# Merging four rows of edges instead of two in a graph network's first layer

### Which function is being tuned?

```python
# layer 0: gather by dst, weigh, sum by src, multiply by W
gathered = x[dst] * edge_weight[:, None]
pre = segment_sum(gathered, src, 8192)
x = layernorm(x + pre @ W.T)
# layer 1: gather by src, tensor product with 9 edge attributes, sum by dst
summand = tensor_product(x[src], edge_attr_9, [w0, w1, w2, w3, w4])
x = layernorm(x + segment_sum(summand, dst, 8192) / sqrt(10))
```

### What does the change do?

Four partitions are merged where two were. After the row sort come the first exchange (partitions at distance one), eight cleaning stages, two further exchanges, and the four final stages that were there. A tile's one-hot matrix has 196 columns where it had 360, and the accumulator of a part is one bank where it was three. Five tiles of a group are fetched on TensorE and three gathered, with seven products per fetched tile where there were four. The gathers have 24 buffers and may run five groups ahead (16 buffers and four groups before). In setup ScalarE, not GpSimd, clears `acc`, and `layer1_tables` is called at the start of the second layer, not in setup. Semaphores that only order an engine's queue become one, `g.turn`.

```diff
-WIN0 = 360
-BANKS = 3
+WIN0 = 196
+BANK = 512
+CLEANEST = 8
-FETCHED = (0, 2, 4, 6)
-GATHERS = (1, 3, 5, 7)
+FETCHED = (0, 1, 3, 4, 6)
+GATHERS = (2, 5, 7)
-FEATS = 16
+FEATS = 24
+AHEAD = 5
-SPAN = 160
+SPAN = 288
-PAIRS = P // 2
+MERGED = 4
+QUADS = P // MERGED
...
@@ setup
-            nc.gpsimd.memset(g.acc[:], 0.0)
...
+            link(nc.vector.tensor_copy(lanes[:, 3, :], pb[:, 0, 2:4]))
+            link(nc.vector.tensor_tensor(lanes[:, 0, 0:1], lanes[:, 2, 0:1], lanes[:, 3, 0:1], ALU.min))
+            link(nc.vector.tensor_tensor(lanes[:, 0, 1:2], lanes[:, 2, 1:2], lanes[:, 3, 1:2], ALU.max))
+            dve.sem_inc(lanes_made, 1)
+            dve.wait_ge(lanes_mirrored, 2)
...
-            layer1_tables(dve)
+            dve.wait_ge(weights_in, 16 * 12)
...
+            nc.scalar.memzero(g.acc[:]).then_inc(acc_zero, 1)
...
@@ first_edges
+    cleans = [(d, d) for d in (n // 2 >> i for i in range(n.bit_length())) if d >= CLEANEST]
     blocks = [(d, d) for d in (n // 2, n // 4, n // 8, P)]
+    merges = stages + cleans + blocks
...
+                if s == n_clean:
+                    for m in (2, 3):
+                        landed = (0, 0, 96, 128)[m]
+                        dve.wait_ge(far_keys_in, landed)
+                        nc.vector.scalar_tensor_tensor(swap[:], far_keys[:], -1.0, g.keys[:], ALU.mult,
+                                                       ALU.is_lt).then_inc(compared, 1)
+                        dve.wait_ge(compared, s + m)
+                        nc.vector.scalar_tensor_tensor(g.keys[:], far_keys[:], -1.0, g.keys[:], ALU.mult,
+                                                       ALU.min).then_inc(keys_merged, 1)
+                        dve.wait_ge(keys_merged, 2 * m - 1)
+                        if m == 2:
+                            nc.vector.tensor_scalar(g.keys[:], g.keys[:], g.cst[:, C_SIGN:C_SIGN + 1], None,
+                                                    ALU.mult).then_inc(keys_merged, 1)
+                        dve.wait_ge(far_w_in, landed)
+                        nc.vector.copy_predicated(g.w_row[:], swap[:], far_w[:]).then_inc(merged, 1)
...
-                nc.vector.tensor_scalar(near_hot[z][:], place[z][:], wanted, None, ALU.is_equal).then_inc(near_made, 1)
+                nc.vector.tensor_scalar(near_hot[z][0], place[z], wanted[0], None, ALU.is_equal)
+                nc.vector.tensor_scalar(near_hot[z][1], place[z], wanted[1], None, ALU.is_equal).then_inc(near_made, 1)
...
-                                pool.wait_ge(summed, k * 2 + (SUMMED0 - 2 * (FEATS // NG) + 2))
+                                pool.wait_ge(summed, k + (SUMMED0 - AHEAD + 1))
...
-                    for part in range(3):
-                        nc.tensor.matmul(to, near_hot[z][:, m * P:(m + 1) * P], x_near[:, a, part, :],
-                                         start=(part == 0), stop=False)
+                    for c in range(2):
+                        for part in range(3):
+                            nc.tensor.matmul(to, near_hot[z][c][:, m * P:(m + 1) * P], x_near[:, a, 3 * c + part, :],
+                                             start=(c == 0 and part == 0), stop=False)
                     last = nc.tensor.matmul(to, rest_hot[z][:, m * P:(m + 1) * P], x_rest[:, a, :], start=False,
                                             stop=True)
...
-                    made = nc.tensor.matmul(pre[:, s, bass.ds(places[i], WIN0)], rows, hot_of[(j % 2) * GROUP + i],
+                    made = nc.tensor.matmul(pre[:, s % 2, bass.ds(places[i], WIN0)], rows, hot_of[(j % 2) * GROUP + i],
...
@@ layer1
         @block.vector
         def _(dve):
+            def layer1_tables(dve):
...
+            layer1_tables(dve)
             nc.vector.memset(zero_bf[:], 0.0).then_inc(zero_made, 1)
```

More of the change, by code:

```diff
@@ L66 @@
 KEY_BIT = 30
-PAIRS = P // 2
-X_PAIRS = [c for c in range(PAIRS) if c % GROUP in FETCHED]
+MERGED = 4
+QUADS = P // MERGED
+TURNS = 3
+X_QUADS = [c for c in range(QUADS) if c % GROUP in FETCHED]
 WIN = 16
@@ L80 @@
 C_SWAP = C_TURN + P
-C_ROW = C_SWAP + P
+C_SWAP2 = C_SWAP + P
+C_ROW = C_SWAP2 + P
 C_UPPER = C_ROW + 1
 C_SIGN = C_UPPER + 1
-C_PLACE = C_SIGN + 1
-C_WANTED = C_PLACE + 2
-C_ALL = C_WANTED + 2
+C_FLIP = C_SIGN + 1
+C_PLACE = C_FLIP + 1
+C_WANTED = C_PLACE + 3
+C_ALL = C_WANTED + 3
 def wigner_121():
@@ L129, in constants @@
     c[:, C_SIGN] = 1.0 - 2.0 * (lane % 2)
[L130 to L134, removed]
+    c[:, C_FLIP] = np.array([1.0, -1.0, -1.0, 1.0])[lane % MERGED]
+    spare = lane < 3 * REST
+    for k in range(2):
+        c[:, C_PLACE + k] = k * P + lane
+        c[:, C_WANTED + k] = k * P + lane - CENTER
+    c[:, C_PLACE + 2] = np.where(spare, 2 * P + lane % REST, 2 * P)
+    c[:, C_WANTED + 2] = np.where(spare, 2 * P + lane % REST - CENTER, -1000)
     return c.astype(np.float32)
@@ L166, in gnn_kernel @@
         g.mix = sb("mix", [P, NA, D], F32)
+        g.tile_start = sb("tile_start", [P, g.TN], F32)
+        g.w_scalar = sb("w_scalar", [P, MUL], F32)
+        g.w_vec = [sb(f"w_vec{i}", [P, MUL], F32) for i in range(2)]
         g.dst_rel = g.dst_col
@@ L269, in _ @@
             w0, w1, w2, w3, w4 = [w.rearrange("u v w -> (u v) w") for w in w_tp]
-            loads = [(w_scalar, w0, w3), (w_vec[0], w1, w2), (w_vec[1], w1, w4)]
+            loads = [(g.w_scalar, w0, w3), (g.w_vec[0], w1, w2), (g.w_vec[1], w1, w4)]
             for to, from_scalars, from_vectors in loads:
@@ L292, in link @@
                 dve.wait_ge(dve_step, steps[0])
[L294 to L341, removed]
@@ L445, in _ @@
             pe.wait_ge(lanes_made, 1)
+            nc.tensor.matmul(pb[:, 0, 2:4], g.cst[:, C_SWAP2:C_SWAP2 + P], lanes[:, 2, :], start=True,
+                             stop=True).then_inc(lanes_mirrored, 1)
+            pe.wait_ge(lanes_made, 2)
             nc.tensor.matmul(pb[:, 0, 0:2], g.cst[:, C_SWAP:C_SWAP + P], lanes[:, 0, :], start=True,
@@ L503, in first_edges @@
     PS = g.SRC_PASSES
[L504 to L509, removed]
+    L = MERGED
+    GROUPS = QUADS // GROUP
+    NF, NG = len(FETCHED), len(GATHERS)
+    BATCHES = len(X_QUADS) // STAGED
+    COLS = QUADS + TURNS - 1
+    OFFS = P + L
+    PER = L * GROUPS
     short = [(RUNS * p, RUNS * k) for p, k in comparators(n // RUNS)]
@@ L530, in first_edges @@
         dst_f, from_lower = swap[:].bitcast(F32), far_keys
[L531 to L536, removed]
+        w_tab = sb("w_tab", [P, L * R * COLS], F32)
+        src_tab = sb("src_tab", [P, L * R * COLS], F32)
+        id_tab = sb("id_tab", [P, L * R * COLS], I32)
+        w_of = [sb(f"w_of{z}", [P, QUADS], F32) for z in range(2)]
+        src_of = [sb(f"src_of{z}", [P, QUADS], F32) for z in range(2)]
+        id_of = [sb(f"id_of{z}", [P, QUADS], I32) for z in range(2)]
         pos = sb("pos", [P, n], BF16)
@@ L556, in first_edges @@
-        rest_far = sb("rest_far", [P, NF * P], BF16)
-        rest_hot = [sb(f"rest_hot{i}", [P, NF * P], BF16) for i in range(2)]
-        msg = [sb(f"msg{i}", [P, NF, D], F32) for i in range(2)]
+        iota = [dst_f[:, k * WIN0:(k + 1) * WIN0] for k in range(3)]
+        node = sb("node", [P, 3, QUADS], I32)
+        x_near = sb("x_near", [P, len(X_QUADS), 6, D], BF16)
+        x_rest = sb("x_rest", [P, len(X_QUADS), D], BF16)
+        spare = [half for buf in (far_w, far_keys) for half in (buf[:].bitcast(BF16),)]
@@ L569, in first_edges @@
+        place_b = ctx.enter_context(nc.psum_tensor("place_b", [P, 2 * BANK], F32))
+        got = ctx.enter_context(nc.psum_tensor("got", [P, 2 * BANK], F32))
+        pre = ctx.enter_context(nc.psum_tensor("l0_pre", [P, 2, BANK], F32))
+        lefts = [place_b[:, 0:BANK], got[:, 0:BANK], got[:, BANK:2 * BANK]]
         w_saved = sem("w_saved")
@@ L627, in group_no, with part_no @@
         def group_no(wd, ws, t, s, j):
-            return (wd * PS + ws) * (R * PER) + t * PER + (s * HALF + j)
+            return (wd * PS + ws) * (R * PER) + t * PER + (s * GROUPS + j)
+        def part_no(wd, ws, t, s):
+            return (wd * PS + ws) * (R * L) + t * L + s
         def like(buf, p, k):
@@ L649, in _ @@
             sp.wait_ge(high_moved, n_sort)
-            for side in range(2):
-                sp.dma_start(g.keys[side:P:2, :], far_keys[1 - side:P:2, :]).then_inc(far_keys_in, 16)
+            for v in range(2):
+                sp.dma_start(g.keys[v:P:2, :], far_keys[1 - v:P:2, :]).then_inc(far_keys_in, 16)
             sp.wait_ge(w_moved, 2 * n_sort)
-            for side in range(2):
-                sp.dma_start(g.w_row[side:P:2, :], far_w[1 - side:P:2, :]).then_inc(far_w_in, 16)
+            for v in range(2):
+                sp.dma_start(g.w_row[v:P:2, :], far_w[1 - v:P:2, :]).then_inc(far_w_in, 16)
+            sp.wait_ge(low_made, n_clean)
+            sp.wait_ge(high_moved, n_clean)
+            for v in range(L):
+                sp.dma_start(far_keys[v:P:L, :], g.keys[3 - v:P:L, :]).then_inc(far_keys_in, 16)
+            sp.wait_ge(w_moved, 2 * n_clean)
```

(162 more changed lines are left out.)

263 lines of the change are left out of this document (122 added, 141 removed).

### What does the profiler show before the change?

One profiled execution on the slowest core, in us unless ns is written; L12 is line 12 of the kernel. 1 busy time (PEld: TensorE's weight loads), 2 busy tenths in 40 slices (PEclk: granted clock), 3 DMA queues, 4 the chain that ended last, 5 costly groups with the idle time before them and its releaser, 6 DMA issues. The chain is left out here.

```text
span 4777.0 us, 70528 instructions
## 1 busy us (share of the span) xinstructions
PE 3697.3 (77%) x17795; PEld 2641.1 (55%) x17796; DVE 2248.5 (47%) x4407; ACT 1124.0 (24%) x1890; POOL 3114.3 (65%) x3160
## 2 busy tenths in 40 slices
PE   1210999999999999987777777777777777777775
PEld 1000666666666666665555555555555555555554
DVE  8999555555555555562333333333333333333334
ACT  2442333333333333341011111111111111111102
POOL 3300666666666666637777777777777777777773
PEclk6555999999999999986777777777777777777776
DMA  1000111111111111122222222222222222222223
GB/s 44 17 5 18 43 42 42 42 42 42 42 42 42 42 42 42 43 86 59 56 56 56 56 56 56 56 56 56 56 56 56 56 56 56 56 56 56 56 56 97
DMA packets 115386, 238.26 MB, mean 50 GB/s; under 512 B 54001, under 2 KB 54145, under 8 KB 114705
## 3 DMA queue, kind: packets, MB, share of 16 engines
q0 software_dynamic: 100784, 208.87, 16.9%
q1 hardware_dynamic: 9954, 20.54, 1.4%
q10 hardware_dynamic: 4608, 8.39, 0.5%
HBM read 227.09 MB, written 8.40 MB: 49 GB/s over the span
## 5 line engine op out<-in xcount | busy, mean ns | idle before, releaser
L1375 POOL DMA_INDIRECT feat<-x,ids x2048 | 1933.2, 944 | 636.5 <-issue 572.2
L989 POOL DMA_INDIRECT l_feat<-in_x,id_of x1024 | 1081.6, 1056 | 724.7 <-PE l_pre L1093 255.7
L1439 PE MATMUL quad<-attr_hot,feat 128*128 128x144 f32 x4096 | 987.2, 359 | 417.8 <-DMA feat<-x,ids 412.7
L1481 DVE TENSOR_TENSOR group<-group,quad 128x504 f32 (+1 forms) x512 | 348.1, 680 | 1685.4 <-PE quad L1439 1685.4
L1439 PEld LDWEIGHTS quad<-attr_hot,feat 128*128 128x128 f32 x4096 | 658.9, 215 | 741.6 <-issue 714.8
L1446 PE MATMUL mixed<-group,mix 128*128 128x192 f32 x2304 | 696.4, 489 | 130.6 <-DVE group L1481 130.6
L1446 PEld LDWEIGHTS mixed<-group,mix 128*128 128x128 f32 x2304 | 654.3, 307 | 175.0 <-DVE group L1481 175.0
L1399 ACT CAST ids<-src_col 128x8 int32 x256 | 50.5, 197 | 2288.9 <-DMA feat<-x,ids 2288.9
L894 DVE TENSOR_SCALAR near_hot<-place,cst 128x512 bf16<-128x512 bf16 x256 | 91.0, 356 | 664.4 <-ACT place L725 661.8
L725 ACT CAST place<-place_b 128x512 bf16<-128x512 f32 x256 | 149.8, 585 | 947.7 <-PE place_b L1050 947.7
L1467 DVE TENSOR_TENSOR attr_hot<-hot,attr_t 128x1152 f32<-128x1152 f32 x256 | 346.7, 1354 | 45.9 <-DVE hot L1461 24.1
(11 more groups left out here) (235 smaller groups left out, 3978.6 us busy)
## 6 DMA issues: line engine op xcount, KB each, us to landing
feat<-x,ids POOLq DMA_INDIRECT x2048, 2.5
l_feat<-in_x,id_of POOLq DMA_INDIRECT x1024, 2.6
attr_in<-in_edge_attr SPq DMA_DIRECT2D x129, 72.0 KB
norm_x<-in_x SPq DMA_DIRECT2D x16, 256.0 KB, 2.8
x<-norm_z ACTq DMA_DIRECT2D x16, 256.0 KB, 2.4
norm_x<-x SPq DMA_DIRECT2D x16, 256.0 KB, 2.7
out<-norm_z ACTq DMA_DIRECT2D x16, 256.0 KB, 2.4
l_feat<-in_x,node POOLq DMA_INDIRECT x64, 2.6
```

Of the source, the lines that this page charges most:

```text
L989: pool.indirect_dma_start(feat[:, slot, :], None, x, bass.IndirectOffsetOnAxis(ap=id_of[s][:, c:c + 1], axis=0)).then_inc(feat_in[slot], 16)
L1375: pool.indirect_dma_start(feat[:, t, :], None, x1, bass.IndirectOffsetOnAxis(ap=ids[t // H][:, t % H:t % H + 1], axis=0),).then_inc(feat_i ...
L1439: nc.tensor.matmul(bank[:, :, bass.ds(off, WIN)], feat[:, t, :], attr_hot[t // H][:, t % H, :, :], start=False, stop=(t % Q == Q - 1), ski ...
L1481: nc.vector.tensor_tensor(to, to, quad[:, q, 0:NA * QUAD_WIN].rearrange("p (m n) -> p m n", m=NA), ALU.add).then_inc(quad_added, 1)
```

### How long did it take before?

| what | before |
|---|---|
| median of 3 runs | 4781.13 us (4779.43 to 4781.89) |
| profiled execution: time, span | 4778.76 us, 4777.0 us |
| setup and sort | about 0 to 490 us |
| first layer's loop | about 490 to 2090 us |
| second layer | about 2150 to 4710 us |
| 1000 to 1500 us (first loop): PE, DVE, ACT, POOL busy | 499.99, 288.84, 195.48, 335.77 us; granted clock 1.00 |
| 250 to 400 us (sort): PE, DVE, ACT, POOL busy | 18.63, 142.77, 59.74, 9.95 us; granted clock 0.50 |
| 2200 to 4700 us (second layer): PE, DVE, ACT, POOL busy | 1913.37, 775.43, 252.25, 1889.84 us; granted clock 0.75 |

### Did it help?

Change in run time: -3.9%.

The changed kernel takes 4595.15 us (median of 8 runs, 4592.78 to 4595.87) against 4780.54 us for the kernel before on the same chip: a ratio of 0.9612, 95% interval 0.9601 to 0.9622. It is 185 us faster. The profiled execution spans 4592.8 us.

The account below looks back on a forecast made before the run. TensorE was taken to bound the first layer's edge loop. Loop, sort stages, exchanges, mirror step and tables summed as 4781 - 290 + 46 + 21 + 3 - 11 = 4550 us, 8 times in 10 between 4490 and 4650.

Parts of the forecast that it names:

- Narrow products scale with their columns: First layer's edge loop, TensorE: f32 products cut from 360 to 196 columns take 0.33 us each instead of about 0.60.
- The other side, a limit by weight loads: First layer's loop: f32 weight loads, 0.49 us a pair, limit narrow products; group 6.2 us, total about 4840; slower given 0.05.
- The other engines keep up: First layer's loop: GpSimd needs three gathers in 5.05 us, was four in 6.19; ScalarE's passes grow a quarter from 39%.
- VectorE's wide instructions would nearly halve: First layer's loop: VectorE's eight wide instructions nearly halve while its near test doubles.
- 256 groups save some 290 us: First layer's loop: a group falls from 6.19 to about 5.05 us, over 256 groups some 290 us less.
- The sort, 67 us: Sort, set by VectorE: eight more cleaning stages cost 46 us, two more exchanges between partitions about 21 us.
- Setup, 8 us less: Setup: a mirror step adds 3 us, and the second layer's tables leaving take away some 11 us.
- the accumulator's clearing was and stays hidden: Setup: clearing the accumulator costs no time before or after the change.
- the mirror step: Setup: a step gained with the change, costing 3 us.
- The tables hide in the second layer: Second layer: making its tables should hide behind the first sixteen gathers, at 1.25 us each with issue gaps.

### Why was the prediction right, and where it was off?

Forecast were 4550 us, between 4490 and 4650, and faster; measured were 4595.15 us. The way and the mechanism were right, and the loop's gain was sized too large by some 40 us, which is nearly all of the 45 us by which the time was missed.

**The main cause.** The kernel is faster because the f32 products that sum a tile's messages have 196 columns where they had 360, in a loop that TensorE filled. This was shown alone: with nothing but those products cut to 196 columns, the other columns left out of the sums, the old kernel took 4565.14 us instead of 4780.8, 216 us less. The changed kernel nets 185 us: its loop is 248 us shorter and its setup 12 us, but its sort is 70 us longer and what follows the loop 6 us. Narrow products without the fifth fetched tile would by these numbers net 216 - 70 + 12 - 6 = 152 us; so the moved tile, with what else changed in the loop, is worth some 33 us. That is an estimate, no run.

**Narrow products scale with their columns: right.** The forecast was 0.33 us each and 2.3 us for 40 short products, 5.05 us a group; a plain group between two turns takes 5.01 us where it took 6.19.

**The other side, a limit by weight loads: it did not happen.** It put a product at 0.49 us, the time of a pair of f32 loads beside products of 360 columns. Products of 196 columns follow each other at 0.33 us, and their pair of loads then shows 0.36 us. One load takes 0.19 us in both kernels; the pair's row runs from the start of the first to the end of the second, so it is 0.19 us plus the distance between the two matmul records of a product, 0.30 us with 360 columns and 0.17 us with 196. The 0.49 us were no floor.

**The other engines keep up: right, with less room than it sounds.** With the products narrowed in the old kernel, four gathers at 1.36 us (1.05 busy, 0.30 of issue) bound the loop at about 5.4 us a group. With three gathers and five fetched tiles TensorE waits for no gather between two turns of the loop. That VectorE's wide instructions would nearly halve was wrong: they fell from 462 to 384 ns, and VectorE is busier than before (308.85 against 288.84 us of 500), but it did not bind.

**"256 groups save some 290 us": the step that failed.** It was the gain of a plain group times 256: at the measured 6.18 and 5.01 us that would be 300 us. The loop saved 248 us, because the price of a turn of 16 groups was put at nothing. At the end of each turn TensorE now stands still about 2.1 us (29.2 us in 14 turns), and after nine of these 14 gaps it ran at 1.2 GHz for up to 3.4 us; the groups at the turns cost 48 us more than plain ones. (The product that clears a bank also lifts the mean group, now 5.32 us, but the kernel before paid about the same.) The reason for the gaps is that the loop's code is loaded again in every turn: 155 records of 16.4 KB in the instruction queue during the loop, about ten a turn, where the old loop had 11 in all. With TensorE's loop written as twice as many turns of half the code there are 12 records, no gap and no fall of the clock, and the kernel takes 4560.56 us, 35 us less. Forty short products a group instead of 20 had made the code too long; this was in the diff and not counted.

**The sort, 67 us: right.** It is 70 us longer; eight stages cost 49.5 us of busy time (forecast 46), two exchanges 21.6 us (forecast 21). This was read from the two traces and not run alone.

**Setup, 8 us less: near, for reasons partly missed.** It is 12.1 us shorter. The second layer's tables, 12.3 us, left as forecast. That "the accumulator's clearing was and stays hidden" was wrong: GpSimd's clearing made VectorE's two casts take 7.91 us where they now take 1.23 us each, and they end 3.2 us sooner. Of the 15.5 us, about 1 us goes to a wait that the tables had hidden and, by difference, some 2.5 us to the mirror step and what else setup does now (forecast 3). With both changes of setup undone the kernel took 4605.21 us, 10 us more.

**The tables hide in the second layer: nearly.** Their making slows GpSimd's first gathers, 3.4 us in all; with the tables back in setup the gathers' sum is 1933.2 us again instead of 1936.6.

**Gathers held back to five groups: the forecast gave them nothing, and that held.** With eight groups allowed instead of five the kernel took 4594.93 us.

### What carries over to other kernels?

When one engine fills a loop, the price of its widest instruction is the gain, but look at once at which engine comes next: here the gathers stood some 0.8 us behind (5.4 against 6.19 us a group), and narrower products with four gathers got no further than that. A sum over groups must be taken over a whole turn of the loop: count the instructions that the busiest engine has in a turn before and after, and look for gaps without a releaser at the turn and for more records in the instruction queue. An engine that seems to do free work in another's shadow may still slow that other engine; compare the duration of the same instruction with and without it.

### What did the runs show of the hardware that was not expected?

- **Loop code that no longer fits.** About ten records of 16.4 KB a turn, 160 KB, and 2.1 us of standstill at each turn; with half the code 12 records for the whole loop and no standstill. The Trainium skill's page "Runtime: NRT & Kernel Launch", section "Instruction fetch mechanics", gives TensorE 128 KiB of instruction memory, refilled in blocks of 16 KiB, and says that a taken branch to a target outside the current window of two pages forces a fetch. The traces agree in the size of the records and in the fetch at the end of the long turn. They do not bear out two pages as the limit here: the halved code of a turn is some five records long, an estimate from the ten, and its branches fetched nothing that the queue shows. That crossing a block is mostly hidden, as the section says, holds inside a turn: the long turns stand still at their end alone.
- **The clock after a short gap.** After 2.13 us of standstill the granted clock was 0.52 for 3.4 us at one turn; at the next turn, after 2.03 us, it was 1.00. The length of the gap did not decide it: the clock fell after nine gaps of 1.80 to 2.36 us and stayed after five of 1.88 to 2.35 us. What decides it, no run here shows.
- **VectorE and GpSimd slow each other.** Two casts of 2,048 int32 columns to f32 took 7.91 us beside GpSimd's clearing and 2.45 us without; gathers issued beside the making of the tables took up to 2.72 us instead of 0.94. The Trainium skill's page "SBUF — State Buffer", section "SBUF: two separate sides", says that the two engines share a pair of ports which one holds for a whole instruction while the other blocks; on VectorE's side it names instructions in a two-port mode or with two SBUF inputs. These durations agree with it; which mode the casts ran in, no row here shows.
